# Router weights taken from the gathered rows, and half of the one-hot turned behind the second FFN layer

### What does this kernel compute?

```python
weights = jnp.einsum('bsd,do->bso', x, W_r).squeeze(-1) + b_r
topk_vals, topk_idx = jax.lax.top_k(weights, K)
threshold = topk_vals[:, -1]
sel_mask = weights > threshold[:, None]
xg = jnp.take_along_axis(x, topk_idx[..., None], axis=1)
h = jax.nn.gelu(jnp.einsum('bkd,df->bkf', xg, W1) + b1)
blk = jnp.einsum('bkf,fd->bkd', h, W2) + b2
gate = (topk_vals > threshold[:, None]).astype(x.dtype)
wg = jnp.take_along_axis(weights, topk_idx, axis=1)
vals = blk * (wg * gate)[..., None]
processed = jnp.zeros_like(x).at[bidx, topk_idx].add(vals)
return processed + x * (~sel_mask)[..., None].astype(x.dtype)
```

### Which lines change?

The router weight of a chosen row is computed anew as the product of the gathered row (`xgT`) with the router's weight vector, which is loaded a second time, laid out by columns of partitions (`wr_cols`, 1 KB); the bias is added on ScalarE. These products stand behind the first layer. Of the eight transposes of the one-hot, the first four stay behind the gather, and the other four, with their copy on ScalarE, go behind the second layer. The warming products ahead of the adds are 6 in place of 14 and write another bank. The scratch for dynamic DMA is set to 1024.

```diff
--- before.py
+++ after.py
@@ -34,6 +34,7 @@
         self.xn = sb("xn", [P, T, D])
         self.ident = sb("ident", [P, P])
         self.wr = sb("wr", [P, D])
+        self.wr_cols = sb("wr_cols", [P, DK])
         self.br = sb("br", [P, 1])
         self.minus_half = sb("minus_half", [P, T])
         self.w1 = sb("w1", [P, DK, DFF])
@@ -49,14 +50,14 @@
 
     def load_ffn(self, nc, sp, io):
         loads = ((self.br[:, :], io["b_r"].rearrange("(o d) -> o d", o=1).partition_broadcast(P)),
-                 (self.slot_no[:, :], io["slot_no"]), (self.b1[:, :], io["b1"]),
+                 (self.slot_no[:, :], io["slot_no"]), (self.b1[:, :], io["b1"]), (self.wr_cols[:, :], io["wr_cols"]),
                  (self.w1[:, :, :], io["w1"].rearrange("(k p) f -> p k f", p=P)),
                  (self.b2[:, :], io["b2"].rearrange("(o d) -> o d", o=1)),
                  (self.w2[:, :, :], io["w2"].rearrange("(t p) d -> p t d", p=P)))
         for dst, src in loads:
             sp.dma_start(dst, src).then_inc(self.ffn_in, 16)
 
-    FFN_LOADED = 6 * 16
+    FFN_LOADED = 7 * 16
 
 
 class Router:
@@ -1111,7 +1112,7 @@
 
 
 
-WARM_FFN, WARM_BACK, WARM_ADDS = 20, 14, 58
+WARM_FFN, WARM_BACK, WARM_ADDS = 20, 6, 58
 
 
 def select_ffn(nc, io, m, router, tag, store_to=None, beside=None):
@@ -1243,11 +1244,7 @@
             act.wait_ge(gathered, 1)
             nc.scalar.activation(xgT[:, :, :].rearrange("p k s -> p (k s)"), ps_xgT, ACT.Copy).then_inc(xgT_ready, 1)
             act.wait_ge(scat_turned, 1)
-            for i in range(2):
-                last = nc.scalar.activation(scatT[:, i * 512:(i + 1) * 512], ps_scat[i][0:CAPACITY, :], ACT.Copy)
-            last.then_inc(scat_ready, 1)
-            act.wait_ge(weights_gathered, 1)
-            nc.scalar.activation(xg_weight[:, :], ps_weight, ACT.Copy).then_inc(weights_taken, 1)
+            nc.scalar.activation(scatT[:, 0:512], ps_scat[0][0:CAPACITY, :], ACT.Copy).then_inc(scat_ready, 1)
             for q in range(len(ps_h)):
                 act.wait_ge(h_ready, q + 1)
                 for i in range(QUARTER):
@@ -1255,15 +1252,24 @@
                     last = nc.scalar.activation(hT[:, f, :], ps_h[q][:, i * CAPACITY:(i + 1) * CAPACITY], ACT.Gelu_apprx_tanh,
                                                 bias=m.b1[:, f:f + 1])
                 last.then_inc(gelu_done, 1)
+            act.wait_ge(weights_gathered, 1)
+            nc.scalar.activation(xg_weight[:, :], ps_weight, ACT.Identity, bias=m.br[0:CAPACITY, 0:1]).then_inc(weights_taken, 1)
             act.wait_ge(weights_taken, 1)
             act.wait_ge(blk_ready, 1)
             nc.scalar.activation(vals_hi[:, :], ps_blk, ACT.Copy, scale=xg_weight[:, 0:1]).then_inc(vals_high, 1)
+            act.wait_ge(scat_turned, 2)
+            nc.scalar.activation(scatT[:, 512:1024], ps_scat[1][0:CAPACITY, :], ACT.Copy).then_inc(scat_ready, 1)
 
         @block.tensor
         def _(pe):
-            def keep_warm(n):
+            def keep_warm(n, bank):
                 for _ in range(n):
-                    nc.tensor.matmul(banks[5][:, 0:P], m.ones_b[:, :], m.ones_b[:, :], start=True, stop=True)
+                    nc.tensor.matmul(bank[:, 0:P], m.ones_b[:, :], m.ones_b[:, :], start=True, stop=True)
+
+            def turn_places(i):
+                for t in range(4 * i, 4 * i + 4):
+                    last = nc.tensor.transpose(ps_scat[i][0:CAPACITY, t % 4 * P:(t % 4 + 1) * P], onehot[:, t, :], m.ident[:, :])
+                last.then_inc(scat_turned, 1)
 
 
             pe.wait_ge(chosen_ready, 1)
@@ -1273,7 +1279,7 @@
                 last = nc.tensor.matmul(ps_pos[:, t + 1:T], m.ones_b[:, :], chosen[:, t:t + 1].to_broadcast([P, n]),
                                         start=False, stop=t == T - 2)
             last.then_inc(pos_ready, 1)
-            keep_warm(WARM_FFN)
+            keep_warm(WARM_FFN, banks[5])
             pe.wait_ge(router.normed, len(router.arrivals))
 
             pe.wait_ge(onehot_ready, 1)
@@ -1282,12 +1288,7 @@
                     last = nc.tensor.matmul(ps_xgT[:, k * CAPACITY:(k + 1) * CAPACITY], m.xn[:, t, k * P:(k + 1) * P], onehot[:, t, :],
                                             start=t == 0, stop=t == T - 1)
             last.then_inc(gathered, 1)
-            for t in range(T):
-                last = nc.tensor.transpose(ps_scat[t // 4][0:CAPACITY, t % 4 * P:(t % 4 + 1) * P], onehot[:, t, :], m.ident[:, :])
-            last.then_inc(scat_turned, 1)
-            for t in range(T):
-                last = nc.tensor.matmul(ps_weight, onehot[:, t, :], x[:, t, WEIGHT:WEIGHT + 1], start=t == 0, stop=t == T - 1)
-            last.then_inc(weights_gathered, 1)
+            turn_places(0)
             pe.wait_ge(xgT_ready, 1)
             for q in range(len(ps_h)):
                 for i in range(QUARTER):
@@ -1296,6 +1297,9 @@
                         last = nc.tensor.matmul(ps_h[q][:, i * CAPACITY:(i + 1) * CAPACITY], m.w1[:, k, f * P:(f + 1) * P],
                                                 xgT[:, k, :], start=k == 0, stop=k == DK - 1)
                 last.then_inc(h_ready, 1)
+            for k in range(DK):
+                last = nc.tensor.matmul(ps_weight, xgT[:, k, :], m.wr_cols[:, k:k + 1], start=k == 0, stop=k == DK - 1)
+            last.then_inc(weights_gathered, 1)
             nc.tensor.matmul(ps_blk, m.ones[:, :], m.b2[0:1, 0:CO], start=True, stop=False)
             for q in range(len(ps_h)):
                 pe.wait_ge(gelu_done, q + 1)
@@ -1304,10 +1308,13 @@
                     last = nc.tensor.matmul(ps_blk, hT[:, f, :], m.w2[:, f, 0:CO], start=False, stop=f == FT - 1)
             last.then_inc(blk_ready, 1)
 
+            turn_places(1)
             pe.wait_ge(scat_ready, 1)
-            keep_warm(WARM_BACK)
+            keep_warm(WARM_BACK, banks[4])
             pe.wait_ge(vals_ready, 1)
             for i in range(ADDS):
+                if i == ADDS // 2:
+                    pe.wait_ge(scat_ready, 2)
                 for n in range(TILES_A_BANK):
                     t = i * TILES_A_BANK + n
                     for part in (vals_hi, vals_lo):
@@ -1315,7 +1322,7 @@
                                                 start=part is vals_hi, stop=part is vals_lo)
                 last.then_inc(out_ready, 1)
             if beside is not None:
-                keep_warm(WARM_ADDS)
+                keep_warm(WARM_ADDS, banks[5])
 
 
 def ffn_tables():
@@ -2034,6 +2041,7 @@
     ffn = {n: np.asarray(inputs["L0_ffn_" + n]) for n in ("W_r", "b_r", "W1", "b1", "W2", "b2")}
     arrays["w_r"] = halves(ffn["W_r"], 0).reshape(1, D)
     arrays["b_r"] = ffn["b_r"]
+    arrays["wr_cols"] = halves(ffn["W_r"], 0).reshape(DK, P).T
     arrays["w1"] = halves(ffn["W1"], 0)
     arrays["b1"] = ffn["b1"].reshape(FT, P).T
     arrays["w2"] = halves(ffn["W2"], 1)
@@ -2045,7 +2053,7 @@
 def kernel(**inputs):
     import concourse.bacc as bacc
     from concourse.bass_utils import run_bass_kernel_spmd
-    nc = bacc.Bacc("TRN2", target_bir_lowering=False)
+    nc = bacc.Bacc("TRN2", target_bir_lowering=False, dynamic_dma_scratch_size=1024)
     tables = layer1_tables() | ffn_tables() | attention_tables()
     cores = [(c // 2, c % 2) for c in range(2 * BATCHES)]
     in_maps = [{"in_" + n: np.ascontiguousarray(a) for n, a in (arrays_of(inputs, *core) | tables).items()} for core in cores]
```

### Where does the old version spend its time?

How to read it: one execution, slowest core, us unless ns; L and a number is a source line. 1 busy time by engine, 2 the same in 40 slices (tenths; PEclk the granted TensorE clock), 3 DMA queues, 4 the chain that set the end, 5 groups by cost and what they waited for, 6 DMA issues and landing times. The chain is left out here.

```text
span 409.6 us, 6544 instructions; the slowest of 8 cores (401.0 to 409.6 us)
## 1 busy us (share of the span) xinstructions
PE 380.6 (93%) x2188; PEld 291.4 (71%) x2188; DVE 275.9 (67%) x661; ACT 219.3 (54%) x483; POOL 196.9 (48%) x201
## 2 busy tenths in 40 slices
PE   6788999999999999999999999999798989999896
PEld 6575777778678787778786777966555667766685
DVE  3696976569768667856688887508746866772831
ACT  1479584467654557654566736312327486770531
POOL 1256566556656273754657753703307466510500
PEclk9699899999999999999999999979789999999899
DMA  7993111000110000000000000800000000000001
GB/s 183 337 222 129 54 64 53 1 2 1 65 53 0 2 0 2 1 2 0 2 1 0 2 2 2 257 25 2 0 1 2 0 2 0 0 2 0 2 2 51
DMA packets 8482, 15.59 MB, mean 38 GB/s; under 512 B 2433, under 2 KB 6018, under 8 KB 8066
## 3 DMA queue, kind: packets, MB, share of 16 engines
q1 hardware_dynamic: 8450, 15.18, 12.7%
HBM read 14.65 MB, written 0.52 MB: 37 GB/s over the span
## 5 line engine op out<-in xcount | busy, mean ns | idle before, releaser
L850 POOL TENSOR_TENSOR swapped<-swapped,sin_sb 128x512 f32<-128x512 f32 x40 | 52.8, 1322 | 45.2 <-ACT swapped L737 45.0
L872 POOL TENSOR_TENSOR v_dec_lo<-v_dec,v_dec_hi 128x512 fp32r<-128x512 f32 x28 | 37.6, 1342 | 37.8 <-ACT v_dec_hi L772 37.8
L915 PE MATMUL proj<-xnT_hi,wkq_hi 128*128 128x512 f32 x74 | 43.5, 588 | 1.9 <-DVE xnT_lo L538 1.6
L862 POOL TENSOR_TENSOR q_dec<-qT,outer_sb 128x512 f32<-128x512 f32 x28 | 39.4, 1406 | 4.0 <-DVE qT L552 4.0
L736 ACT ACTIVATE swapped<-proj 64x512 f32<-64x512 f32 x37 | 22.0, 595 | 30.5 <-PE proj L915 30.5
L1748 POOL TENSOR_TENSOR probs_lo_c<-probs_c,probs_hi_c 128x512 fp32r<-128x512 f32 (+3 forms) x29 | 27.8, 974 | 18.5 <-ACT probs_hi_c L1791 18.3
L592 DVE TENSOR_TENSOR oT_lo<-ps_o,oT_hi 128x512 fp32r<-128x512 f32 x28 | 19.3, 689 | 25.1 <-ACT oT_hi L781 25.1
L761 ACT ACTIVATE v_dec<-v_rows,vdecay_sb 128x128 f32<-128x128 f32 x112 | 35.6, 390 | 0.2
L781 ACT ACTIVATE oT_hi<-ps_o 128x512 fp32r<-128x512 f32 x28 | 16.7, 595 | 35.4 <-PE ps_o L985 35.4
L982 PE MATMUL ps_o<-q_dec,state 128*128 128x128 f32 x224 | 30.4, 279 | 3.7 <-issue 2.9
L985 PE MATMUL ps_o<-scores,v_rows 128*128 128x512 f32 x64 | 33.6, 608 | 0.0
(11 more groups left out here) (299 smaller groups left out, 988.9 us busy)
## 6 DMA issues: line engine op xcount, KB each, us to landing
raw_kq<-in_wkq SPq DMA_DIRECT2D x4, 640.0 KB, 6.3
raw_wo<-in_wo SPq DMA_DIRECT2D x4, 512.0 KB, 4.0
w<-in_w SPq DMA_DIRECT2D x2, 1024.0 KB
x_sb<-in_x SPq DMA_DIRECT2D x4, 256.0 KB, 4.5
decay_sb<-in_decay SPq DMA_DIRECT2D x1, 1024.0 KB, 14.1
outer_sb<-in_outer SPq DMA_DIRECT2D x1, 1024.0 KB, 15.0
rope_c<-in_a_rope SPq DMA_DIRECT2D x1, 1024.0 KB, 7.3
sel_in_c<-in_a_sel SPq DMA_DIRECT2D x1, 768.0 KB, 7.4
```

Source lines behind the costliest of these rows:

```text
L850: nc.gpsimd.tensor_tensor(swapped[:, r % NSWAP, :], swapped[:, r % NSWAP, :], sin[:, f * HALF:(f + 1) * HALF], ALU.mult)\
L862: nc.gpsimd.tensor_tensor(q_dec[:, s % 2, :, :], qT[:, f, :, i * P:(i + 1) * P], outer[:, g * GROUP:(g + 1) * GROUP, :], ALU.mult).then_in ...
L872: nc.gpsimd.tensor_tensor(v_dec_lo[:, n % 2, :], v_dec[:, n % 2, :], v_dec_hi[:, n % 2, :].bitcast(F32), ALU.subtract)\
L915: last = nc.tensor.matmul(dst, lhs(k, a), rhs(k, b), start=i == 0, stop=i == len(PRODUCTS) - 1)
```

### How fast was the old version?

| | us |
|---|---|
| median of 3 runs | 411.33 (407.26 to 413.6) |
| the profiled execution | 411.45 |
| its span, slowest core (core 5) | 409.6 |
| spans of cores 0 to 7 | 404.4, 409.2, 401.8, 403.6, 409.5, 409.6, 401.0, 404.6 |
| mean granted TensorE clock of cores 0 to 7 | 0.981, 0.969, 0.986, 0.981, 0.964, 0.966, 0.991, 0.976 |
| busy on core 5 | PE 380.6 (93%), VectorE 275.9, ScalarE 219.3, GpSimd 196.9 |

### What happened to the run time?

New time over old: 0.9887, so faster.

The median went from 411.45 us to 406.9 us (20 executions each; 407.26 to 413.60 before, but for one of 447.98, and 404.91 to 408.48 after); the ratio is 0.9887, with a 95% interval of 0.987 to 0.9903, so 4.65 us were gained. The profiled execution of the changed kernel took 407.15 us, its slowest core (now core 6) 404.7 us.

The account below looks back on a forecast made before the run. TensorE's chain was taken to bound both FFN calls: 1.1 us saved in each, 2.2 in all, gave 409.1 us; possible clock relief of up to 4.6 us moved the likeliest time to 408.5, range 404.0 to 412.0 us.

Parts of the forecast that it names:

- Plain sum: Both FFN calls: first layer starts 1.35 us earlier, new weight matmuls cost 0.27 us; net 1.1 us a call, 409.1 us.
- Work behind the second layer costs nothing: Four transposes moved behind the second layer, where TensorE waits for vals_lo, replace eight of fourteen warming matmuls; no cost counted.
- The clock: First FFN call: fewer thin matmuls just ahead of the half-clock drop on cores 1, 4, 5; up to 4.6 us more gained.
- full relief: First FFN call: all cores spared the clock drop, 4.6 us more gained, 404.5 us; one chance in three.
- The rival: Moved work shifts the clock's fall; a further core or stretch, such as the call's end, loses 4.6 us: about 414 us.

### Why was the prediction right, and which of its terms was too small?

**The measured outcome and its cause.** The kernel went from 411.45 to 406.9 us. The cause is what was taken from between the gather and the first layer: 16 one-column products of 1.09 us and four transposes. This acts twice. It shortens TensorE's chain in each of the two FFN calls (14.67 to 13.53 us and 12.50 to 11.37 us, from gather to adds, on cores at full clock), by 1.14 + 1.13 = 2.3 us together. And taking away the one-column products takes away the long stretches at half clock (granted 0.50, so 1.2 GHz) that they bring on: before, three of eight cores lost 3.2 to 4.9 us in the first call; after, two lost 1.6 and 1.7. The slowest of eight cores sets the time, so what a few cores lose counts in full. By subtraction the second effect is about as large as the first, 4.65 - 2.3 = 2.4 us; that is an estimate, since whatever else differed is in it too. In the two profiled executions the slowest cores were 4.9 us apart: 2.3 of it the shorter chain, 1.6 the clock in the first call, 1.0 outside the calls.

**That these one-column products are behind the long stretches was shown by exchange.** ("Undisturbed" are cores under 414 us, without the 16 us that a stretch of lower clock ahead of the first call added to many cores there, whatever the kernel.) With the 16 products put back into the changed kernel, ahead of the first layer, the calls had losses of 3 us and more nine times in sixteen (eight cores, two calls), and eleven times in a second run. With 19 wide products of 128 columns that took as long in their place there was none in sixteen, though six of those eight cores were disturbed ones, on which the two kernels differ little (420.1 and 419.5 us). The undisturbed cores decide: they took 407.4 and 408.2 us on average with the one-column products, 403.8 with the wide ones, at nearly the same plain cost (1.0 and 0.9 us a call), and 406.5 us or more 20 times in 30, 25 in 32 and 0 in 30. With the weights alone moved, and all transposes left, no long loss was seen and none of 48 undisturbed cores took 406.5 us, against 17 of 62 of the kernel before beside it.

**Plain sum (right).** The prediction had 1.1 us a call: the first layer 1.35 earlier, 0.27 for the new weight products. Measured from gather to first layer were 5.58 and then 4.12 us, 1.46 earlier; from first to second layer 0.33 more (4.28 and 4.61), where the forecast had 0.27. The net, 1.13, was as forecast. The halves don't add up: moving the weights alone gave 0.9 us a call, moving the transposes alone 0.4, both 1.1. Part of the reason is that with both gone the copy of the gathered rows sets the first layer's start: TensorE's weight load now waits 0.20 us for it.

**Work behind the second layer costs nothing (right).** The forecast gave no cost to the four transposes moved there. From the second layer to the adds it took 4.80 us in the first call and 2.85 in the second, before and after at full clock. In the second call the four transposes (0.63 us) and six warming products ran beside `vals_hi` and `vals_lo`, as forecast.

**The clock (right in kind, too small in size).** The prediction named the half clock of cores 1, 4 and 5 and the one-column products ahead of it, but gave full relief one chance in three, and added only 0.6 us for it (409.1 to 408.5). The relief was partial, worth 2.4 us by the subtraction above, and it came in nearly every execution: of 160 core spans of the changed kernel only two are 406.5 us or more. The price of full relief, 4.6 us, was too large for the traced execution: it is the gap from core 1 to the next core's span, but core 5, the slowest, had lost only 17.91 - 14.67 = 3.2 us in that call; without the fall it would still have taken 406.4 us and been the slowest. The measured 406.9 lies between the two cases that had been reckoned with, all of the drop spared (404.5) and none (409.1), since two cores still fell, later and for less. The stated range, 404.0 to 412.0 us, held both cases and even the time of before (411.45), so lying inside it says little about the size of this term.

**The rival (a further stretch falls to half clock; not so here, yet real).** The second call of the changed kernel ran at full clock on all eight cores. With only the transposes moved and the one-column products left, two of eight cores lost 3.2 us there, and the undisturbed cores took 405.9 us where those of before took 404.3: on these cores half of this change, made alone, gains nothing.

The Trainium skill, "TensorE: Matmul & The Clock Gate", section "HAM oscillation — how this bites in real kernels", puts such falls down to gaps in which TensorE is idle while it waits for DMA. The trace differs: on core 1 before, TensorE counts as busy for 5.00 of 5.00 us in the stretch where the clock fell to 0.62 and for 3.00 of 3.00 at 0.50, and with one-column products in place of wide ones of the same length the undisturbed cores took 3.6 us longer. The same page's section "What's actually happening" has two levels, 1.2 and 2.4 GHz; this case's trace agrees: the granted clock of the second layer's stretch was 1.00 on core 0 before and 0.50 on core 1, and one of that layer's products took 379 ns on core 0 and up to 689 ns on core 1.

**What stays open.** Why the kernel before fell only in its first call in its trace, and the changed kernel with one-column products in both, isn't explained, nor why the changed kernel, with four such products in place of 16, still has short stretches; which cores fall differs between executions. The one-column products (f32, stationary operand 128x64) and the wide ones that replaced them (bf16, 128x128) differ in type and stationary operand as well, and no run kept these and changed the columns alone. The changed kernel itself wasn't run on the chips of the experiments, so its 401.9 us stand beside their numbers across chips. The new scratch size and the 1 KB load were not tried alone; with them in it and the 19 wide products the undisturbed cores took only about the plain cost more than those of the changed kernel (403.8 against 401.9).

### What carries over to other kernels?

Compare the granted clock of the same stage on all cores before pricing a change: where some cores run it at 0.50 and others at 1.00, the slowest core's time can hang on a few small products in or ahead of that stage. Here such products on TensorE's chain cost more than their duration: 16 one-column products of 1.09 us were followed by losses of 3.2 to 4.9 us on some cores, and 19 wide ones of 1.22 us by none of that length. Put such sums where the data is already gathered (four products in place of 16), and let independent work stand where the engine waits for another.

### What was not expected of the hardware?

TensorE's busy share stayed at 100% through a fall of the clock (5.00 of 5.00 us at a granted 0.62, first call, core 1 before), and one-column products, busy by the profile for their full 1.09 us, preceded it. Put behind the first layer, the same 16 products still went with half clock on six of eight cores in the first call, costing 1.7 to 3.3 us each instead of the 3.2 to 4.9 with the products ahead of it. And a fall can turn up in another stage: the second call, never at half clock in the trace of before, lost 3.2 to 4.4 us on five of eight cores once the one-column products stood in the changed kernel.
